# A four-stage transformer-like kernel: one mask in four of six lookups on GpSimd, softplus on GpSimd, four ternary tiles in flight

## The diff under test

GpSimd makes the fourth mask (e = 3) of lookups 1 to 6, with a semaphore of its own; the two semaphores of the masks are looked up by number where the matmuls and the index loads wait. The bias halving and the softplus arithmetic move to GpSimd, but for the reciprocal. The ternary tiles get four buffers in place of two, so that a load waits for the tile four before. The orders of all five engines are rearranged: the core of it is below.

```diff
-        q_b = [sb(f"q_b{i}", [P, QC], BF16) for i in range(2)]
+        QB = 4
+        q_b = [sb(f"q_b{i}", [P, QC], BF16) for i in range(QB)]
...
+        POOL_MASKS = {le: i + 1 for i, le in enumerate([(1, 3), (2, 3), (3, 3), (4, 3), (5, 3), (6, 3)])}
+        DVE_MASKS = {le: i + 1 for i, le in enumerate([(l, e) for l in range(NL) for e in range(GROUPS) if (l, e) not in POOL_MASKS])}
...
             def load_ternary(q):
-                i = q % 2
-                if q < 2:
-                    pool.wait_ge(idx_in[IR - 1], 16)
+                if q < QB:
+                    pool.wait_ge(idx_in[IR - 1 if q < 2 else NL - 1], 16)
                 else:
-                    pool.wait_ge(q_add, q - 1)
+                    pool.wait_ge(q_add, q - QB + 1)
...
+            def masks_pool(l, e):
+                pool.wait_ge(ent_in, 1)
+                pool.wait_ge(idx_in[l], 16)
+                w = lookup_width(l)
+                n = GROUPS * l + e
+                if n >= MR:
+                    pool.wait_ge(mk_used, n - MR + 1)
+                g.tensor_scalar(mask[n % MR][:, :, 0:w], idx[l % IR][:, 0:4 * w].rearrange("p (j w) -> p j w", w=w),
+                                entry[:, e:e + 1], None, ALU.is_equal).then_inc(mk_pool, 1)
...
+            spread_rows()
             first_step()
-            spread_rows()
             identity()
+            gate_bias()
             head_mask()
             gate_blocks()
+            softplus_first()
+            masks_pool(1, 3)
             ln_pow(1, 0)
+            masks_pool(2, 3)
             ln_shift(1, 0)
+            softplus_last()
+            masks_pool(3, 3)
+            load_ternary(1)
             load_ternary(0)
-            load_ternary(1)
             ln_pow(1, 1)
+            masks_pool(4, 3)
             ln_shift(1, 1)
+            masks_pool(5, 3)
+            masks_pool(6, 3)
+            load_ternary(2)
+            load_ternary(3)
             ln_pow(2, 0)
             ln_shift(2, 0)
-            load_ternary(2)
             ln_pow(2, 1)
-            load_ternary(3)
+            load_ternary(4)
+            load_ternary(5)
...
```

On VectorE the eight softplus steps and the six masks are gone, the first ternary tile is quantized behind the last mask (before: in between lookups 6 to 8), and tile 4 ahead of the softmax of the first sequence (before: behind the second half of the third norm). On TensorE the lookups run ahead of the first `f_up`:

```diff
             lookup(1, 0)
             lookup(1, 1)
+            lookup(1, 2)
+            lookup(1, 3)
             ln_turn(1, 0)
-            ln_turn(1, 1)
-            lookup(1, 2)
-            gate(0, 0)
-            gate(1, 0)
-            lookup(1, 3)
             lookup(2, 0)
             lookup(2, 1)
             lookup(2, 2)
+            ln_turn(1, 1)
             lookup(2, 3)
             lookup(3, 0)
+            gate(0, 0)
+            gate(1, 0)
...
             lookup(6, 3)
-            f_up(0, 0)
-            f_up(1, 0)
             lookup(7, 0)
...
             lookup(8, 0)
             lookup(8, 1)
-            f_down(0, 0)
+            lookup(8, 2)
+            lookup(8, 3)
...
```

More of the change, by code:

```diff
@@ L203, in per_seq @@
             return [sem(f"{name}_{b}") for b in range(SQ)]
-        x_in, q_in = per_seq("x_in"), [sem(f"q_in{i}") for i in range(2)]
+        x_in, q_in = per_seq("x_in"), [sem(f"q_in{i}") for i in range(QN)]
         idx_in = [sem(f"idx_in{i}") for i in range(NL)]
@@ L270, in load_idx @@
                 if l >= IR:
-                    sy.wait_ge(mk_ok, GROUPS * (l - IR + 1))
+                    sy.wait_ge(mk_ok, DVE_MASKS[l - IR, GROUPS - 2])
+                    if (l - IR, GROUPS - 1) in POOL_MASKS:
+                        sy.wait_ge(mk_pool, POOL_MASKS[l - IR, GROUPS - 1])
+                    else:
+                        sy.wait_ge(mk_ok, DVE_MASKS[l - IR, GROUPS - 1])
                 src = dn_idx[c] if kind == "D" else gu_idx[l] if c < GCH else gr_idx[f]
@@ L355, in head_mask, with gate_bias, softplus_first, softplus_last @@
                 g.memset(quarter[:], 0.25).then_inc(qtr, 1)
+            def gate_bias():
+                pool.wait_ge(gate_in, 16)
+                g.tensor_scalar(bias_h[:], bias_g, 0.5, None, ALU.mult).then_inc(bh, 1)
+            def softplus_first():
+                pool.wait_ge(sp_a, 3)
+                g.tensor_scalar(sp[:, 3, :], sp[:, 2, :], 1.0, None, ALU.add).then_inc(sp_d, 1)
+                pool.wait_ge(sp_d, 1)
+                g.tensor_scalar(sp[:, 5, :], sp[:, 3, :], 1.0, 1e-30, ALU.subtract, ALU.max).then_inc(sp_d, 1)
+                g.tensor_scalar(sp[:, 7, :], sp[:, 3, :], 1.0, None, ALU.is_equal).then_inc(sp_e, 1)
+                g.tensor_scalar(sp[:, 0, :], decay_p, 0.0, None, ALU.max).then_inc(sp_e, 1)
+                pool.wait_ge(sp_e, 1)
+                g.tensor_tensor(sp[:, 7, :], sp[:, 7, :], sp[:, 2, :], ALU.mult).then_inc(sp_e, 1)
+                g.tensor_tensor(sp[:, 4, :], sp[:, 4, :], sp[:, 2, :], ALU.mult).then_inc(sp_e, 1)
+            def softplus_last():
+                pool.wait_ge(sp_d, 3)
+                pool.wait_ge(sp_e, 4)
+                g.tensor_tensor(sp[:, 6, :], sp[:, 6, :], sp[:, 4, :], ALU.mult).then_inc(sp_d, 1)
+                pool.wait_ge(sp_d, 4)
+                g.tensor_tensor(sp[:, 6, :], sp[:, 6, :], sp[:, 7, :], ALU.add).then_inc(sp_d, 1)
+                pool.wait_ge(sp_d, 5)
+                g.tensor_tensor(sp[:, 6, :], sp[:, 6, :], sp[:, 0, :], ALU.add).then_inc(sp_d, 1)
+                pool.wait_ge(sp_d, 6)
+                g.tensor_scalar(decay_2[:], sp[:, 6, :], -8.0, None, ALU.mult).then_inc(sp_d, 1)
+                g.tensor_scalar(decay_1[:], sp[:, 6, :], -4.0, None, ALU.mult).then_inc(sp_d, 1)
             def gate_blocks():
@@ L413, in _ @@
             t_sum_up(6, 0)
+            t_pow(0)
             t_sum_up(1, 1)
@@ L497, in ternary_abs @@
                 i = q % 2
-                act.wait_ge(q_in[i], 16 * (q // 2 + 1))
-                s.activation(q_a[i][:], q_b[i][:], ACT.Abs).then_inc(q_abs, 1)
+                act.wait_ge(q_in[q], 16)
+                if q >= 2:
+                    act.wait_ge(q_add, q - 1)
+                s.activation(q_a[i][:], q_b[q % QB][:], ACT.Abs).then_inc(q_abs, 1)
             def ternary_mean(q, j):
@@ L555, in _ @@
             lookup_high(0)
+            lookup_high(1)
             ln_norm_odd(1, 0)
             ln_copy(1, 0)
+            lookup_high(2)
             gate_tanh(0, 0, 0)
+            gate_tanh(0, 1, 0)
             gate_tanh(1, 0, 0)
-            lookup_high(1)
             gate_tanh(1, 1, 0)
+            decay(0, 0)
             decay_square(0, 0)
+            decay(1, 0)
+            ln_norm_odd(1, 1)
+            lookup_high(3)
             decay_square(1, 0)
-            gate_tanh(0, 1, 0)
@@ L565, in _ @@
-            lookup_high(2)
-            decay(0, 0)
-            decay(1, 0)
+            ln_copy(1, 1)
+            lookup_high(4)
             multiplier(0)
[L569 to L575, removed]
             gate_tanh(0, 0, 1)
             gate_tanh(0, 1, 1)
+            lookup_high(5)
+            gate_tanh(1, 0, 1)
+            gate_tanh(1, 1, 1)
@@ L578, in _ @@
+            decay(0, 1)
+            decay_square(0, 1)
+            decay_square(1, 1)
+            decay(1, 1)
+            lookup_down(0)
+            ternary_abs(0)
             ternary_abs(1)
-            gate_tanh(1, 0, 1)
+            multiplier(1)
+            ternary_mean(0, 0)
+            lookup_down(1)
             ln_norm_odd(2, 0)
-            gate_tanh(1, 1, 1)
-            decay_square(0, 1)
+            ternary_mean(0, 1)
+            lookup_down(2)
             ln_copy(2, 0)
-            lookup_high(5)
@@ L599, in _ @@
+            ternary_out(1)
+            ternary_abs(3)
             f_silu(5, 0)
[L600 to L603, removed]
+            ternary_mean(2, 1)
             f_silu(0, 1)
-            ternary_mean(2, 0)
+            ternary_mean(3, 0)
             f_silu(1, 1)
+            ternary_mean(3, 1)
             ln_norm_odd(3, 0)
-            ternary_mean(2, 1)
-            ternary_abs(3)
             f_silu(2, 1)
             ln_copy(3, 0)
-            ternary_mean(3, 0)
+            ternary_out(2)
@@ L613, in _ @@
+            ternary_abs(4)
             f_silu(3, 1)
-            ternary_mean(3, 1)
-            ternary_out(2)
             qk_even(0)
+            ternary_mean(4, 0)
+            ternary_abs(5)
+            ternary_mean(4, 1)
+            ternary_out(3)
             f_silu(4, 1)
-            ternary_out(3)
             f_silu(5, 1)
@@ L621, in _ @@
             s_exp(0, 1)
-            ternary_abs(4)
+            ternary_out(4)
+            pb_copy(0)
+            ternary_mean(5, 0)
             v_copy(0)
[L624 to L627, removed]
+            ternary_mean(5, 1)
             ln_copy(3, 1)
             qk_even(1)
-            ternary_mean(5, 0)
-            ternary_mean(5, 1)
-            ternary_out(4)
+            ternary_out(5)
             v_copy(1)
@@ L637, in _ @@
             t_silu(0, 0)
-            ternary_out(5)
+            t_silu(1, 0)
             t_square(0, 0)
             pb_copy(1)
+            t_square(1, 0)
             t_high(0, 0)
-            t_silu(1, 0)
             t_silu(2, 0)
```

(320 more changed lines are left out.)

51 lines of the change are left out of this document (19 added, 32 removed).

## The program it belongs to

```python
x = x + gated_linear_recurrence(layernorm(x))        # a scan over the 256 tokens; decay from softplus(a_param)
x = x + ghost_ffn(layernorm(x))                      # weights are lut[idx], lut of 16 values
x = x + attention(layernorm(x))                      # softmax over features, fp32
x = x + ternary_ffn(layernorm(x))                    # weights quantized in groups of 64, rms norm inside

def ghost_ffn(x):                                    # gate_idx, up_idx (688, 256), down_idx (256, 688)
    h = silu(x @ lut[gate_idx].T) * (x @ lut[up_idx].T)
    return h @ lut[down_idx].T

def ternary_quant(w):                                # w.astype(bfloat16), groups of 64
    scale = clip(mean(abs(w_g)), 1e-08)
    q = clip(round(w_g / scale), -1, 1)
    return w + ((q * scale) - w)
```

## Baseline

| | |
|---|---|
| median of 3 runs | 133.74 us (132.56 to 133.88) |
| the profiled execution's own time | 133.41 us |
| its span, slowest core | 131.9 us (cores: 129.2 to 131.9) |
| TensorE matmul busy | 120.4 us, 91% |
| VectorE busy | 102.9 us, 78% |
| ScalarE busy | 75.3 us, 57% |
| GpSimd busy | 28.4 us, 22% |

### Its profile

One profiled execution on the slowest core, in us unless ns is written; L12 is line 12 of the kernel. 1 busy time (PEld: TensorE's weight loads), 2 busy tenths in 40 slices (PEclk: granted clock), 3 DMA queues, 4 the chain that ended last, 5 costly groups with the idle time before them and its releaser, 6 DMA issues.

```text
span 131.9 us, 3523 instructions; the slowest of 8 cores (129.2 to 131.9 us)
## 1 busy us (share of the span) xinstructions
PE 120.4 (91%) x990; PEld 87.3 (66%) x990; DVE 102.9 (78%) x256; ACT 75.3 (57%) x148; POOL 28.4 (22%) x55
## 2 busy tenths in 40 slices
PE   4996997989899999999999999899689998999990
PEld 1332453435348499679875877556488997999990
DVE  4479999999999999977698928589971799465662
ACT  0401389986999514275954295816375776467810
POOL 4803330301300003012002020102000268024560
PEclk9999999999999999999999999999977999999999
DMA  3798999925000000506002360000000000000013
GB/s 34 169 305 272 290 247 147 287 107 159 7 0 5 0 0 2 85 0 79 1 5 28 51 73 9 2 0 0 5 0 0 0 0 5 0 0 5 5 34 125
DMA packets 5298, 8.39 MB, mean 64 GB/s; under 512 B 544, under 2 KB 3616, under 8 KB 5280
## 3 DMA queue, kind: packets, MB, share of 16 engines
q1 hardware_dynamic: 3648, 6.59, 17.8%
q0 software_dynamic: 1632, 1.57, 9.1%
HBM read 9.21 MB, written 0.52 MB: 74 GB/s over the span
## 4 chain that ended last, share of the span: by engine, by line
PE 59%; DVE 15%; issue 12%; DMA 4%; ACT 3%; POOL 2%; DVEq 2%; SPq 0%; ACTq 0%; POOLq 0%
PE bank L1167 43%; PE bank L1206 10%; DMA idx<-gu_idx 4%; DVE mask L809 3%; PE bank L1185 3%; POOL ln_rs L368 2%; PE bank L1257 1%; PE bank L1331 1%; DVE fw_lo L814 1%; ACT L523 1%; PE bank L1224 1%; DVE xn L787 1%; DVE ln_mv L776 1%; DVE xn L795 1%; DVE g_tx L834 1%
## 5 line engine op out<-in xcount | busy, mean ns | idle before, releaser
L1206 PE MATMUL bank<-mask,table 128*32 128x512 bf16 (+1 forms) x432 | 24.9, 369 | 2.4 <-DVE mask L809 1.5
L809 DVE TENSOR_SCALAR mask<-idx,entry 128x2048 bf16<-128x2048 int16 (+1 forms) x36 | 24.3, 717 | 2.6 <-DMA idx<-gu_idx 2.6
L1206 PEld LDWEIGHTS bank<-mask,table 128*32 128x32 bf16 x432 | 10.2, 96 | 15.1 <-issue 8.5
L1167 PE MATMUL bank<-n_hi,tw 128*128 128x256 f32 x64 | 17.2, 304 | 1.9 <-DVE n_lo L800 1.9
L1167 PE MATMUL bank<-n_lo,tw 128*128 128x256 f32 x64 | 16.4, 290 | 0.0
L368 POOL TENSOR_TENSOR ln_rs<-ln_ve,minus_half 128x2 f32<-128x2 f32 x8 | 7.0, 874 | 35.5 <-DVE ln_ve L780 35.4
L1167 PEld LDWEIGHTS bank<-n_hi,tw 128*128 128x128 f32 x64 | 12.5, 196 | 2.8 <-issue 2.5
L379 POOL TENSOR_TENSOR t_acc<-t_acc,t_sq 128x256 f32<-128x256 f32 x12 | 9.3, 775 | 23.4 <-ACT t_sq L550 22.8
L1167 PE MATMUL bank<-n_hi,fw_hi 128*128 128x256 f32 x44 | 14.1, 320 | 0.0
L1167 PEld LDWEIGHTS bank<-n_lo,tw 128*128 128x128 f32 x64 | 12.7, 198 | 0.1
L1167 PE MATMUL bank<-n_hi,fw_lo 128*128 128x256 f32 x44 | 12.4, 282 | 0.0
(11 more groups left out here) (125 smaller groups left out, 262.1 us busy)
## 6 DMA issues: line engine op xcount, KB each, us to landing
idx<-gu_idx SPq DMA_DIRECT2D x4, 512.0 KB, 9.3
idx<-dn_idx SPq DMA_DIRECT2D x3, 512.0 KB, 4.3
q_b<-w_gu POOLq DMA_DIRECT2D x4, 256.0 KB, 6.6
idx<-gr_idx SPq DMA_DIRECT2D x2, 384.0 KB, 5.5
xr<-L_attn_x SPq DMA_DIRECT2D x2, 256.0 KB, 8.3
q_b<-w_pr POOLq DMA_DIRECT2D x2, 256.0 KB, 4.5
out<-xr SPq DMA_DIRECT2D x4, 128.0 KB, 1.7
qkw<-L_attn_Wq SPq DMA_DIRECT2D x1, 256.0 KB, 4.7
```

The lines of the kernel that those rows point to most:

```text
L809: v.tensor_scalar(mask[n % MR][:, :, 0:w], idx[l % IR][:, 0:4 * w].rearrange("p (j w) -> p j w", w=w), entry[:, e:e + 1], None, ALU.is_equ ...
L1167: ins = mm(place, l, r, start=first and ins is None, stop=last and i == len(terms) - 1, skip_group_check=True)
L1206: last = mm(lookup_bank(l)[j * QUAD:(j + 1) * QUAD, :], table[:, e, k, :], mask[n % MR][:, j, 0:w], start=(e, k) == (0, 0), stop=(e, k) == ...
```

## Measured

Change in run time: +21.9%.

The changed kernel takes 162.41 us (median, 162.31 to 164.08) against 133.73 us before: the ratio of the two is 1.219, 95% interval 1.210 to 1.228. The profiled execution's span is 162.5 us; VectorE is busy 124.9 us (before 102.9) although work was taken from it, GpSimd 61.7 us (before 28.4), TensorE 130.2 us (before 120.4).

The account below looks back on a forecast made before the run. The prediction took VectorE to set the pace of the lookup stage, with TensorE's idle time as what can be won; 133.7 - 0.7 (lookups) - 0.7 (late hole) = 132.3 us, range 129.2 to 136.8 us.

Parts of the forecast that it names:

- VectorE sets the pace of the lookups, and TensorE's idle time is what can be won: Lookup stage: VectorE busy 4.85 and 5.00 of 5 us; 0.7 us won of TensorE's 2.3 us idle time.
- VectorE and GpSimd exclude each other: Lookup stage: a GpSimd mask can stop VectorE in turn, read from a power ending just behind two VectorE masks.
- A GpSimd mask takes 1.9 us: Six lookup masks on GpSimd: 0.83 ns an element, 1.9 us for 2048 and 1.5 us for 1536, 10.6 us in all.
- Half of GpSimd's time stops VectorE: Lookup stage: half of 10.6 us falls on waiting VectorE instructions, 5.3 us lost against 5.4 us saved.
- The slower side would be 137 us: Lookup stage: nearly all 10.6 us stops VectorE, stage 5.2 us longer, kernel about 137 us; slower by over 1%: 0.34.
- 0.7 us from the late hole: TensorE's 1.85 us hole between 90 and 100 us: earlier ternary loads and quantizing of tiles 4 and 5 win 0.7 us.

## Review

### Why the prediction was wrong

**What caused the outcome.** The kernel became 28.7 us slower, and 23.8 us of this went when the six masks were put back on VectorE with all else of the change kept (138.6 us). Each mask on GpSimd takes about 5.4 us (4.15 us for the two small ones) and stops VectorE, which sets the pace of the lookup stage, for nearly that long: in the changed kernel the masks and norms left on VectorE take 27.3 us longer than their unstopped lengths. With the masks alone put on GpSimd in the kernel before, the time was 163.5 us; with the masks on VectorE and six spare GpSimd instructions of their shape that no lookup waits for, 168.8 us. The other 4.9 us came with the rest of the change and were not taken apart.

TensorE starves meanwhile. From 15 to 20 us it was busy 2.09 of 5 us, and its granted clock was 0.67 there and 0.50, the 1.2 GHz level, from 20 to 25 us, where a matmul of the lookups took 632 ns; one shortly after 30 us, at a clock of about 1.0, took 379 ns. Over the kernel their mean rose from 369 to 465 ns. What the clock alone costs was not measured.

**VectorE sets the pace of the lookups, and TensorE's idle time is what can be won.** Right as a reading, and the reason why the loss is so large: TensorE had only 1.11 and 1.21 us idle in the 5 us from 10 and from 20 us, but everything that stops VectorE there lengthens the kernel. Putting back the 27.3 us of standing less the 4.0 us of removed masks gives 23.3 us, where putting the masks back won 23.8 us. (The prediction had 4.2 us for these masks; two of the six are small, 0.60 us each.) The balance does not close for every kernel: with the masks alone put on GpSimd, VectorE's busy time rose by 17.5 us and the kernel's by 29.8 us.

**VectorE and GpSimd exclude each other.** Right. In the trace before, a power on GpSimd ended just behind two VectorE masks that had begun earlier; in the trace after, VectorE stands for GpSimd in the same way, a 128x256 norm for 5.54 us. The Trainium skill, page "SBUF — State Buffer", section "Who interferes with whom", says that the pair of ports shared by the two engines is locked for a whole instruction, against VectorE instructions in a two-port mode or, where GpSimd reads SBUF as a mask does, with two SBUF inputs. By that rule, the trace agrees in the main: beside a GpSimd mask a scan with two SBUF inputs took 3.62 us in place of 0.67 us, and a subtraction with PSUM and one SBUF input ran at its usual 0.69 us. The scan ended 0.33 us ahead of the mask, so it was not held for the mask's whole length.

**A GpSimd mask takes 1.9 us.** This is the step that failed. It was worked out from two affine selects, an instruction that writes by position (0.83 ns an element). The mask took 5.44 us at 2048 elements and 4.15 us at 1536, which is 2.5 ns an element; six of them 30.7 us in place of 10.6 us. The page before held nearer rows: the sum of squares on GpSimd, 128x256 in 775 ns, and the trace the product of 128x128 in 455 ns, which give (775 - 455) / 128 = 2.5 ns an element. The Trainium skill, page "GPSIMD Engine Reference", section "4.1 Engine selection", calls one-input work there roughly line-rate; the measured 2.5 ns an element decides against that for this compare of int16 with a column, which runs like the two-input add and product above.

**Half of GpSimd's time stops VectorE.** Failed too, at the true length: 27.3 of 30.7 us, 89%. The order puts several masks in a row on VectorE, which are stopped at once, and the few instructions that could run are fixed behind them. At the length that the prediction assumed, the half was about right: with the masks on VectorE and six spare GpSimd instructions of a third of the size, the first of them 2.05 us long and all six about 11.3 us of work, VectorE's busy time grew by 5.7 us and the kernel by 4.6 us. That is near the 5.3 us that the prediction had put down for the standing; at the true size it was five times as much. So both misses point back to the length of one mask.

**The slower side would be 137 us.** It had the mechanism, nearly all of GpSimd's time stopping VectorE, but with the same wrong size. With 30.7 us in place of 10.6 us, the same sum gives 30.7 - 5.4 = 25.3 us, against the 28.7 us measured.

**0.7 us from the late hole.** Failed: tiles 4 and 5 quantized sooner were to win it, but TensorE's idle time in the late hole was 1.85 us before (90 to 100 us) and 1.74 us after (120 to 130 us). With the masks back on VectorE, everything else that the change does still left the kernel 3.0% slower than before (138.6 us). Which part does it stays open.

**Work queued behind the masks was not counted.** The prediction left out that norm shifts, softplus steps and ternary loads would stand behind the masks in GpSimd's order. With the masks on VectorE and mere waits in their places on GpSimd, and nothing stopped, the kernel took 147.4 us, 8.8 us over 138.6 us. With the masks alone put on GpSimd in the kernel before, VectorE was idle for 8.1 us until a norm's power came (before: 1.7 us), 6.4 us of it for one power behind a mask. How much of the 28.7 us this is was not measured.

### What to carry to other kernels

An instruction moved from VectorE to GpSimd is priced by GpSimd's rate for the same kind of work, a compare or an add by the adds in the trace and not by a memset or an affine select; here it was 5.4 us for 0.70 us on VectorE. Where the trace shows one of the two engines ending just behind the other, nearly the whole length of a long GpSimd instruction has to be charged to VectorE when VectorE sets the pace (89% here; half with instructions of 2 us). Then look at what else GpSimd has to deliver in order: a long instruction in front of small steps that others wait for costs a second time.

### What the runs showed of the hardware

- A compare on GpSimd, 128 partitions, int16 in, bf16 out, against a column: 5.44 us for 2048 elements, 4.15 us for 1536, 2.05 us for 680, so 2.5 ns an element and about 0.3 us; at 2048 elements 7.8 times VectorE's 0.70 us.
- Size is no protection for the instruction that stands: a VectorE tensor-scalar of two elements took 5.33 us beside a GpSimd mask, 0.17 us without. Nor does it matter whether anyone needs what GpSimd makes: with six spare masks VectorE's busy time rose by 29.5 us.
- The exclusion goes both ways, and how the standing is split changed with the lengths: with whole spare masks VectorE stood 29.5 us, with half ones 8.7 us, while GpSimd's instructions of about 2.9 us (an estimate from the two lengths of whole masks) took 3.7 us.
- The subtraction that takes PSUM and one SBUF tile was not stopped (0.69 us inside a GpSimd mask); a f32 norm with one SBUF tile in and out was (5.54 us in place of 0.44 us).
